# Masking the attention scores on GpSimd ahead of the exponential, and the value product moved within a step

## The chip, the cores and the metric

The kernel runs on one core of a Trainium2 chip, all in float32. The metric is the device time of the whole program in microseconds (us). The core's engines are called TensorE (PE in the profile), VectorE (DVE), ScalarE (ACT), GpSimd (POOL) and SyncE (SP, which issues the DMAs). Each takes its own instructions in order and meets the others by semaphores.

## What is computed

The reference works on x of 16 elements x 256 positions x 128 features: a two-layer transformer, then a mixture of experts, linear attention and the experts again (the "tail"). The change touches only the attention of the transformer:

```python
q, k, v = x @ wq, x @ wk, x @ wv             # 16 heads of 64
k, v = cat(mem_k, k), cat(mem_v, v)          # 32 memory keys ahead: 288 keys
dots = einsum('bhid,bhjd->bhij', q, k) * SCALE
dots = einsum('bhij,hk->bkij', dots, pre)    # heads mixed
dots = where(causal, neg, dots)
vk = top_k(dots, 64)[0][..., -1:]            # the 64th largest score of each row
dots = where(dots < vk, neg, dots)
attn = softmax(dots)
attn = einsum('bhij,hk->bkij', attn, post)   # heads mixed again
out = einsum('bhij,bhjd->bhid', attn, v) ... @ wo + bo
```

A feed-forward block follows, with layer norms ahead of both.

## The kernel before

**Steps.** One step is the attention of one batch element in one layer, and 32 of them are run: a loop of four passes with eight steps each (`STEPS = 8`). Two elements are interleaved, so that while one step's scores are searched, the feed-forward of the element before (`done`) and the projections and scores of the one that comes next (`coming`) are computed beside it. In half of the steps a new element is brought in ("new" in `order`), which needs one layer norm more.

**Tiles.** A step has 32 tiles (`TILES`); tile t holds 8 query positions x 16 heads on 128 partitions and the `width(t) = 8 * (t + 1) + 32` keys that they can see: 40 to 288 columns. For each tile SP gathers the scores into one tile, `pe_mix` mixes the heads, `act_copy` copies the result to `scores(n)` (negated for t < 10, the `low` tiles), GpSimd adds the causal edge (`pool_mask`, 8 columns), and DVE searches the 64 largest (`dve_top`). DVE takes two tiles at a time (t and t + 1, "pair t"): MAX8 finds eight values, MATCH_REPLACE8 strikes them out, up to eight rounds. From t = 10 it first splits a row into the larger and smaller of its halves (four two-input max/min per pair, L688 and L689) so that the first rounds search half the columns; from t = 18 it splits once more (L709, L710). Tiles 0 to 3 have at most 64 keys and need no search.

**Behind the search.** ScalarE exponentiates (`act_exp`) as soon as the largest value is known, while DVE is still searching. At the end of the pair DVE multiplies each tile of exponentials by (score >= threshold), with the row sums accumulated (L724), and inverts the two sums (`dve_inverse`, L644). GpSimd scales the head mixing matrix by the inverse sum (`pool_spost`, L796), TensorE mixes and transposes (`pe_post`, L555), ScalarE copies (`act_probs`).

**Order.** It is written out by hand, for every engine, by t: `MIX_PLAN` says which tiles are mixed at iteration t (four ahead of the search; tiles 0 to 15 of the next step from t = 24 on), `PLAN` which side jobs TensorE does there: the value product over the probabilities (`av1` at 2 and 6, `av0` at 18 and 24), the output products (`wo1` at 10, `wo0` at 28), feed-forward (`turn_ff`, `up` at 14, `down` at 16), `turn_qkv` and `qk` at 20, `dots0` at 22, `dots1` at 26 and 28, and `v`, the projection of the values for the next step, at 30. ScalarE's jobs follow the same plan with a delay of two for av. DVE adds `wo1` and takes statistics for the feed-forward after round r = 24 of pair 14, adds `wo0` after round r = 40 of pair 30, adds `down` ahead of pair 18, and takes the statistics for "new" ahead of pair 18 and for "qkv" ahead of pair 20 (ahead of 18 in a step without "new"). The next step's tiles 0 to 9 get their minima in pairs 28 and 30 (L648).

The score buffers of tiles from t = 12 on are a ring of `XS = 6`; `act_copy` waits until DVE is done with the tile that had the place. The order of GpSimd in iteration t is:

```python
pool_spost(pool, n - 2); pool_spost(pool, n - 1)
for k in mixing(s, t): pool_mask(pool, k)
pool_finish(pool, s, t); pool_prepare(pool, s, t)   # the layer norms
```

## Time and profile before

| | |
|---|---|
| time, three runs | 4967.74 us median (4960.43 to 4977.77) |
| the profiled execution | 4957.73 us, its span 4956.0 us |
| DVE busy | 4123.4 us, 83% |
| PE busy | 3852.0 us, 78% |
| ACT busy | 2073.8 us, 42% |
| POOL busy | 1070.1 us, 22% |
| mean granted clock of TensorE | 0.789 of 2.4 GHz |

The profile is of one execution. Busy time is the union of an engine's instructions, and a busy PE is not PE at its peak, since the ends of matmuls are modelled and their length depends on the granted clock (1.0 or 0.5). A group's row gives its line, engine and operation, the output and inputs with shapes, the count, the busy time and the mean length of one instruction in ns, and then the engine's idle time just ahead of the group with what ended it. "x2" in a row of the timeline is a run of equal instructions merged.

### The profile page before, as it was taken

The page shows a single profiled execution, that of the slowest core. Times are in us where ns is not written, and L with a number is a line of the kernel's source. Part 1 is how long each engine was busy: PE and PEld are TensorE (multiplying, and loading weights), DVE is VectorE, ACT ScalarE, POOL GpSimd, SP SyncE. Part 2 cuts the span into 40 slices and gives each one's busy share as a digit, 9 for nine tenths or more (in the row PEclk, how much of TensorE's full clock was granted, in tenths as well). Part 3 has the DMA queues.
Part 4 walks back from the last instruction along what each step waited for, and adds up shares of the span by engine and source line. Part 5 has one row for each costly group of instructions (what it writes and reads, how often), then busy time and mean ns, then how long its engine had stood idle before and what let it go on. Part 6 is the DMA issues. An engine that isn't in the chain of part 4 may idle for free. (4 is left out here: it accounts for less than half of the span.)

```text
span 4956.0 us, 88313 instructions
## 1 busy us (share of the span) xinstructions
PE 3852.0 (78%) x22038; PEld 2750.9 (56%) x22038; DVE 4123.4 (83%) x24352; ACT 2073.8 (42%) x6762; POOL 1070.1 (22%) x2760
## 2 busy tenths in 40 slices
PE   4787778777777777787777777777778758898688
PEld 3555555555555555455555555555555537765477
DVE  4999999989999999899999998999999832365522
ACT  2444444434444444444444443444444313322133
POOL 1222222212222222222222222222222121011110
PEclk8777777777777778777777886877777759877699
DMA  2111111111111111111111111111111010000000
GB/s 77 25 26 26 26 24 24 24 23 25 24 24 24 25 27 23 24 26 24 26 24 26 25 18 29 25 25 24 26 25 24 14 37 1 1 1 1 1 1 18
DMA packets 176839, 110.41 MB, mean 22 GB/s; under 512 B 74946, under 2 KB 173380, under 8 KB 176324
## 3 DMA queue, kind: packets, MB, share of 16 engines
q1 hardware_dynamic: 176324, 104.64, 11.9%
q8 instruction: 190, 3.11, 0.3%
q14 instruction: 325, 2.66, 0.2%
HBM read 16.52 MB, written 2.10 MB: 4 GB/s over the span
## 5 line engine op out<-in xcount | busy, mean ns | idle before, releaser
L701 DVE MATCH_REPLACE8 left<-top,left 128x112 f32<-128x112 f32 (+16 forms) x4064 | 1026.5, 263 | 0.0
L715 DVE MAX8 top<-left 128x8 f32<-128x104 f32 (+17 forms) x3808 | 870.6, 272 | 3.5
L555 PE MATMUL bank<-spost,e 128*128 128x128 f32 (+15 forms) x2816 | 601.4, 352 | 336.7 <-POOL spost L796 336.7
L796 POOL TENSOR_SCALAR spost<-post,rtotal 128x128 f32<-128x128 f32 x1024 | 430.3, 430 | 1717.3 <-DVE rtotal L644 1248.1
L548 PE MATMUL bank<-gathered,pre 128*128 128x288 f32 (+30 forms) x2048 | 586.4, 408 | 217.1 <-DMA gathered<-dots 183.7
L555 PEld LDWEIGHTS bank<-spost,e 128*128 128x128 f32 (+15 forms) x2816 | 427.2, 209 | 507.3 <-POOL spost L796 392.6
L548 PEld LDWEIGHTS bank<-gathered,pre 128*128 128x128 f32 x2048 | 407.4, 237 | 369.8 <-DMA gathered<-dots 249.6
L715 DVE MAX8 top<-left_again 128x8 f32<-128x92 f32 (+27 forms) x1792 | 535.0, 349 | 0.0
L604 ACT COPY mixed<-bank 128x136 f32<-128x136 f32 (+19 forms) x640 | 202.4, 337 | 778.8 <-PE bank L548 435.3
L625 ACT COPY pT<-bank 128x128 f32<-128x128 f32 (+11 forms) x1536 | 327.2, 263 | 267.3 <-PE bank L555 259.9
L701 DVE MATCH_REPLACE8 left_again<-top,left_again 128x92 f32<-128x92 f32 (+13 forms) x1344 | 413.3, 324 | 0.0
L609 ACT ACTIVATE e<-mixed,nmax 128x136 f32<-128x136 f32 (+19 forms) x640 | 266.5, 465 | 311.6 <-DVE nmax L704 311.2
L443 PE MATMUL bank<-kT,qT 64*128 64x288 f32 (+1 forms) x2112 | 373.6, 472 | 16.7 <-ACT dots L572 14.8
L701 DVE MATCH_VALUE_LOAD left<-top,left 128x8 f32 x4064 | 335.2, 82 | 4.4
L461 PE MATMUL bank<-pT,v 128*64 128x128 f32 x3136 | 335.6, 320 | 3.3 <-PEq L946 3.3
L443 PEld LDWEIGHTS bank<-kT,qT 64*128 64x128 f32 x2112 | 275.3, 228 | 96.1 <-ACT dots L572 52.0
L791 POOL TENSOR_TENSOR mixed<-mixed,causal 128x8 f32<-128x8 f32 x640 | 155.3, 247 | 795.1 <-ACT mixed L604 787.5
L572 ACT COPY dots<-bank 128x288 f32<-128x288 f32 (+1 forms) x1056 | 293.7, 355 | 34.5 <-PE bank L443 27.9
L724 DVE SCALAR_TENSOR_TENSOR e<-mixed,top,e 128x136 f32<-128x136 f32 (+19 forms) x640 | 257.5, 449 | 60.8 <-ACT e L609 60.8
L461 PE MATMUL bank<-pT_short,v 32*64 32x128 f32 x2080 | 261.3, 333 | 0.0
L461 PEld LDWEIGHTS bank<-pT,v 128*64 128x64 f32 x3136 | 188.3, 151 | 100.5 <-issue 98.7
L506 PE MATMUL bank<-xnT,wq 128*128 128x256 f32 x528 | 198.8, 465 | 27.5 <-ACT xnT L575 27.5
(206 smaller groups left out, 6932.8 us busy)
## 6 DMA issues: line engine op xcount, KB each, us to landing
gathered<-dots SPq DMA_DIRECT2D x32, 144.0 KB
gathered<-dots SPq DMA_DIRECT2D x32, 140.0 KB
gathered<-dots SPq DMA_DIRECT2D x32, 136.0 KB
v<-in_mem_v SPq DMA_DIRECT2D x33, 128.0 KB, 2.2
gathered<-dots SPq DMA_DIRECT2D x32, 132.0 KB
gathered<-dots SPq DMA_DIRECT2D x32, 128.0 KB
ew<-in_ew SPq DMA_DIRECT2D x16, 256.0 KB, 5.3
gathered<-dots SPq DMA_DIRECT2D x32, 124.0 KB
```

The lines of the kernel that those rows point to most:

```text
L443: nc.tensor.matmul(bank[:, 0:WI[half]], qT[lo:lo + DH, h // 2, half * P:(half + 1) * P], kT[lo:lo + DH, h // 2, 0:WI[half]], start=True, s ...
L461: last = nc.tensor.matmul(side_bank[b][lo:lo + DH, c * P:(c + 1) * P], v[base(k):base(k) + m, stream, k, h * DH:(h + 1) * DH], pT[half][k] ...
L548: nc.tensor.matmul(mix_bank[k % 2][:, 0:w], pre[:, now[n // TILES], :], gathered[:, k % DR, 0:w], start=True, stop=True).then_inc(s_mix, 1)
L555: last = nc.tensor.matmul(post_bank[n % 2][base(k):base(k) + m, k * P:(k + 1) * P], powers(n)[:, j:j + m], spost[:, n % 2, :], start=True, ...
L572: act.copy(dots[half][:, n, :], bank[:, 0:WI[half]]).then_inc(free, 1)
L604: act.copy(scores(n), mix_bank[k % 2][:, 0:w]).then_inc(s_x, 1)
L609: act.activation(powers(n), scores(n), ACT.Exp, bias=column(nmax, n)).then_inc(s_e, 1)
L625: last = act.copy(pT[half][k][rows, :, at:at + ROWS], post_bank[n % 2][rows, k * P:(k + 1) * P].rearrange("p (h i) -> p h i", i=ROWS))
L701: at[n] = link(dve.match_replace(to, top[:, n % TOPS, r - 8:r], remaining(n, r - 8), TAKEN))
L715: at[n] = link(dve.max(top[:, n % TOPS, r:r + 8], remaining(n, r)))
L724: at[n] = link(dve.scalar_tensor_tensor(out=powers(n), in0=scores(n), scalar=top[:, n % TOPS, c:c + 1], in1=powers(n), op0=ALU.is_le if is ...
L796: pool.tensor_scalar(spost[:, n % 2, :], post[:, now[n // TILES], :], column(rtotal, n), 1.0, ALU.mult, ALU.mult).then_inc(s_spost, 1)
```

## The change

- The tiles that need a search, except t = 30 and 31 (`is_cut`), are no longer masked by DVE behind the exponential. GpSimd computes `below` = (score < threshold) x a large negative number (`pool_below`, one tensor_scalar) and adds it to the scores (`pool_cut`, one tensor_tensor). ScalarE then exponentiates with the row sum accumulated, one iteration later than before.
- The sums are inverted by GpSimd, as a power of -1, at the head of `pool_spost`.
- `top` has eight places instead of four, and the ring of scores eight instead of six; `left_again` is packed into `left`.
- `v`, the projection of the values, moves from t = 30 of the step before to t = 12 of the step itself; its buffer is single, and the memory rows are brought by SP at tile 22 of the step.
- DVE adds `down` and takes the statistics that came ahead of pair 18 and 20 inside these pairs, after round r = 8.
- From t = 6 on, TensorE's post products, ScalarE's copies of them and GpSimd's scaling come at the end of the iteration, behind the side jobs and masks.

The core of the diff:

```diff
-DR, XS, ES, TOPS = 4, 6, 4, 4
...
+def is_cut(n):
+    return TOPK < width(n % TILES) and not is_last(n)
...
+def is_last(n):
+    return n % TILES >= TILES - 2
...
-        plan[30].append(("v", n))
+        plan[12].append(("v", n))
     return plan
-MIX_PLAN, LOW_PLAN = mix_plan(), low_plan()
+MIX_PLAN, LOW_PLAN, POST_PLAN = mix_plan(), low_plan(), post_plan()
+POSTS_FIRST = 4
 FIRST_LOWS = 6
-ADD_WO1, BRING, ADD_DOWN, KMEM, ADD_WO0 = 14, 16, 18, 18, 30
+ADD_WO1, ADD_DOWN, ADD_WO0, QKV_NEW = (14, 24), (18, 8), (30, 40), (20, 8)
+BRING, KMEM, VMEM = 16, 18, 22
 PLAN = side_plan(0)
 ACT_PLAN = side_plan(2)
 FIRST_JOBS = [("turn_qkv", 0)] + [("qk", c) for c in range(NC_H)] + [("dots0", h) for h in range(H)] \
-    + [("v", n) for n in range(6)] + [("dots1", h) for h in range(H)]
+    + [("dots1", h) for h in range(H)]
...
-        v = sb("v", [P, 2, 3, H * DH])
+        v = sb("v", [P, 3, H * DH])
...
         gathered = sb("gathered", [P, DR, J])
         mixed = sb("mixed", [P, XS, J])
         mixed_early = sb("mixed_early", [P, packed(EARLY)])
-        left = sb("left", [P, 2, J])
-        left_again = sb("left_again", [P, 2, J])
+        left = sb("left", [P, 2, J + J // 2])
+        below = sb("below", [P, 2, J])
         top = sb("top", [P, TOPS, TOPK])
         nmax = sb("nmax", [P, TILES])
...
+        minus_one = sb("minus_one", [P, 2])
...
             def sp_vmem(sp, s):
                 emptied(sp, s, ("v", 1))
-                sp.dma_start(v[0:MKV, (s + 1) % 2, 0, :].rearrange("m (h d) -> m h d", h=H),
-                             a["mem_v"][coming[s]].rearrange("h m d -> m h d")).then_inc(s_vmem, 16)
+                sp.dma_start(v[0:MKV, 0, :].rearrange("m (h d) -> m h d", h=H),
+                             a["mem_v"][now[s]].rearrange("h m d -> m h d")).then_inc(s_vmem, 16)
...
             def act_exp(act, n):
+                if is_cut(n):
+                    act.wait_ge(s_cut, cuts(n + 1))
                 if not is_low(n):
                     act.wait_ge(s_nmax, highs(n + 2) // 2 if n % 2 == 0 else highs(n + 1) // 2)
+                    if is_cut(n):
+                        act.activation(powers(n), scores(n), ACT.Exp, bias=column(nmax, n),
+                                       accum_out=column(total, n)).then_inc(s_e, 1)
+                        return
                     act.activation(powers(n), scores(n), ACT.Exp, bias=column(nmax, n)).then_inc(s_e, 1)
                     return
                 act.wait_ge(s_low, lows(n + 1))
-                if width(n % TILES) <= TOPK:
-                    act.activation(powers(n), scores(n), ACT.Exp, bias=column(nmax, n), scale=-1.0,
-                                   accum_out=column(total, n)).then_inc(s_elow, 1)
-                else:
-                    act.activation(powers(n), scores(n), ACT.Exp, bias=column(nmax, n), scale=-1.0) \
-                       .then_inc(s_elow, 1)
+                act.activation(powers(n), scores(n), ACT.Exp, bias=column(nmax, n), scale=-1.0,
+                               accum_out=column(total, n)).then_inc(s_elow, 1)
...
-            def dve_inverse(dve, n):
-                wait(dve, s_spost, n + 2 - TILES)
-                pair = slice(n % TILES, n % TILES + 2)
-                dve.reciprocal(rtotal[:, pair], total[:, pair]).then_inc(s_r, 1)
...
-                rest_again = {n: left_again[:, n % 2, 0:w[n]] for n in again}
-                larger_again = {n: left_again[:, n % 2, 0:w[n] // 2] for n in again}
-                smaller_again = {n: left_again[:, n % 2, w[n] // 2:w[n]] for n in again}
+                larger_again = {n: left[:, n % 2, w[n]:w[n] + w[n] // 2] for n in again}
+                rest_again = {n: left[:, n % 2, w[n] // 2:w[n] + w[n] // 2] for n in again}
...
                 for n in picky:
                     dve.wait_ge(s_masked, mixed_at[n] + 1)
+                    wait(dve, s_thr, cuts(n - 1))
+                    if n >= TOPS and is_cut(n - TOPS):
+                        dve.wait_ge(s_cut, cuts(n - TOPS + 1))
                     if not is_low(n):
                         one, two = scores(n)[:, 0:w[n] // 2], scores(n)[:, w[n] // 2:w[n]]
                         at[n] = link(dve.tensor_tensor(larger[n], one, two, ALU.max))
...
-                        at[n] = link(dve.max(top[:, n % TOPS, r:r + 8], remaining(n, r)))
-                    if t == ADD_WO1 and r == 24:
+                        found = dve.max(top[:, n % TOPS, r:r + 8], remaining(n, r))
+                        if is_cut(n) and r + 8 > cut(n % TILES):
+                            found.then_inc(s_thr, 1)
+                        else:
+                            at[n] = link(found)
+                    if (t, r) == ADD_WO1:
                         dve_finish(dve, s)
-                    if t == ADD_WO0 and r == 40:
+                    if (t, r) == ADD_DOWN:
+                        dve_down(dve, s)
+                    dve_prepare(dve, s, (t, r))
+                    if (t, r) == ADD_WO0:
                         dve_wo(dve, s, 0, s % 2)
                 for n in picky:
+                    if is_cut(n):
+                        continue
                     c = cut(n % TILES)
                     exp_done(dve, n)
                     dve.wait_ge(s_dve, at[n])
-                    at[n] = link(dve.scalar_tensor_tensor(
+                    dve.scalar_tensor_tensor(
                         out=powers(n), in0=scores(n), scalar=top[:, n % TOPS, c:c + 1], in1=powers(n),
-                        op0=ALU.is_le if is_low(n) else ALU.is_ge, op1=ALU.mult, accum_out=column(total, n)))
...
+            def pool_below(pool, n):
+                c = cut(n % TILES)
+                pool.wait_ge(s_thr, cuts(n + 1))
+                wait(pool, s_cut, cuts(n - 1))
+                pool.tensor_scalar(below[:, n % 2, 0:width(n % TILES)], scores(n), top[:, n % TOPS, c:c + 1],
+                                   -MASKED if is_low(n) else MASKED, ALU.is_gt if is_low(n) else ALU.is_lt,
+                                   ALU.mult).then_inc(s_below, 1)
+            def pool_cut(pool, n):
+                pool.wait_ge(s_below, cuts(n + 1))
+                pool.tensor_tensor(scores(n), scores(n), below[:, n % 2, 0:width(n % TILES)], ALU.add) \
+                    .then_inc(s_cut, 1)
             def pool_spost(pool, n):
-                pool.wait_ge(s_r, pairs(n))
+                if n % 2 == 0:
+                    summed(pool, n)
+                    summed(pool, n + 1)
+                    wait(pool, s_spost, n + 2 - TILES)
+                    pair = slice(n % TILES, n % TILES + 2)
+                    pool_link(pool, pool.tensor_tensor(rtotal[:, pair], total[:, pair], minus_one[:, :], ALU.pow))
                 wait(pool, s_post, n - 1)
                 pool.tensor_scalar(spost[:, n % 2, :], post[:, now[n // TILES], :], column(rtotal, n), 1.0,
...
                                      dots[t // HALF][i:i + ROWS, :, 0:width(t)]).then_inc(s_gath[k % DR], 16)
-                        if t == HALF and s > 0:
-                            sp_vmem(sp, s - 1)
-                    if tiles:
-                        sp_vmem(sp, STEPS - 1)
+                        if t == VMEM:
+                            sp_vmem(sp, s)
                     wait(sp, s_vmem, 16 * vmems(STEPS))
...
                         for k in mixing(n // TILES, n % TILES):
                             pe_mix(pe, k)
-                        if n:
-                            pe_post(pe, n - 2)
-                            pe_post(pe, n - 1)
+                        if n % TILES <= POSTS_FIRST:
+                            for k in posting(n // TILES, n % TILES):
+                                pe_post(pe, k)
                         for name, k in PLAN[n % TILES] + PLAN[n % TILES + 1]:
                             pe_side(pe, n // TILES, name, k)
+                        if n % TILES > POSTS_FIRST:
+                            for k in posting(n // TILES, n % TILES):
+                                pe_post(pe, k)
                     pe_post(pe, tiles - 2)
                     pe_post(pe, tiles - 1)
...
-                        if n % TILES != EARLY:
-                            for k in mixing(n // TILES, n % TILES):
-                                act_copy(act, k)
-                        for k in lowering(n // TILES, n % TILES):
-                            act_exp(act, k)
-                        for k in (n, n + 1):
-                            if not is_low(k):
+                        s, t = n // TILES, n % TILES
+                        for k in mixing(s, t):
+                            act_copy(act, k)
+                        for k in lowering(s, t):
+                            if not is_cut(k):
                                 act_exp(act, k)
-                        if n % TILES == EARLY:
-                            for k in mixing(n // TILES, n % TILES):
-                                act_copy(act, k)
-                        late = n % TILES == FIRST_HIGH - 2
-                        for k in range(n - 4 if n % TILES == FIRST_HIGH else n - 2, n):
-                            if k >= 0 and not late:
+                        if t and is_cut(n - 2):
+                            act_exp(act, n - 2)
+                            act_exp(act, n - 1)
+                        if t == TILES - 2:
+                            act_exp(act, n)
+                            act_exp(act, n + 1)
+                        if t <= POSTS_FIRST:
+                            for k in posting(s, t):
                                 act_probs(act, k)
-                        for name, k in ACT_PLAN[n % TILES] + ACT_PLAN[n % TILES + 1]:
-                            act_side(act, n // TILES, name, k)
+                        for name, k in ACT_PLAN[t] + ACT_PLAN[t + 1]:
+                            act_side(act, s, name, k)
+                        if t > POSTS_FIRST:
+                            for k in posting(s, t):
+                                act_probs(act, k)
                     act_probs(act, tiles - 2)
                     act_probs(act, tiles - 1)
...
-                            n = TILES * s + t
-                            if n:
-                                pool_spost(pool, n - 2)
-                                pool_spost(pool, n - 1)
+                            done_now = [TILES * s + k for k in (t - 2, t - 1) if t and is_cut(k)]
+                            if t <= POSTS_FIRST:
+                                for n in posting(s, t):
+                                    pool_spost(pool, n)
+                            for n in done_now:
+                                pool_below(pool, n)
+                            for n in done_now:
+                                pool_cut(pool, n)
+                            pool_finish(pool, s, t)
+                            pool_prepare(pool, s, t)
                             for k in mixing(s, t):
                                 pool_mask(pool, k)
-                            pool_finish(pool, s, t)
-                            pool_prepare(pool, s, t)
+                            if t > POSTS_FIRST:
+                                for n in posting(s, t):
+                                    pool_spost(pool, n)
                     if tiles:
```

## Rows read from the trace of the kernel before

**Rows 1.** The page, first part: busy us, share of the span, instructions.
```profile
PE 3852.0 (78%) x22038; PEld 2750.9 (56%) x22038; DVE 4123.4 (83%) x24352; ACT 2073.8 (42%) x6762; POOL 1070.1 (22%) x2760
```

**Rows 2.** Busy time by stretch; then granted clock, DMA share, GB/s.
```profile
1000.00:1970.00 970.00, 753.52 (x4118) 524.49 (x4116) 926.12 (x5871) 441.04 (x1520) 228.97 (x624) 0.78 0.15 25
...
657.29:670.98 13.69, 10.49 (x44) 7.85 (x44) 11.27 (x63) 8.04 (x33) 2.34 (x8) 0.62 0.14 26
```
(The order is PE, PEld, DVE, ACT, POOL.)

**Rows 3.** Groups of DVE's instructions, whole span.
```profile
L724 DVE SCALAR_TENSOR_TENSOR e<-mixed,top,e 128x136 f32<-128x136 f32 (+19 forms) x640 | 257.5, 449 | 60.8 <-ACT e L609 60.8
...
L644 DVE RECIPROCAL rtotal<-total 128x2 f32<-128x2 f32 x512 | 80.8, 166 | 16.2
```

**Rows 4.** Timeline of DVE, 618 to 728: start us, length us.
```profile
618.20 0.48 DVE L736 BATCH_NORM_STATS2 bst<-z 128x6 f32<-128x128 f32 x2
...
670.02 0.49 DVE L724 SCALAR_TENSOR_TENSOR e<-mixed,top,e 128x264 f32<-128x264 f32 x1 [2.38 <-ACT e L609]
...
671.06 0.28 DVE L688 TENSOR_TENSOR left<-mixed 128x140 f32<-128x140 f32 x1
...
671.50 0.39 DVE L688 TENSOR_TENSOR left<-mixed 128x144 f32<-128x144 f32 x1
...
679.00 0.28 DVE L746 TENSOR_TENSOR z<-z,bank 128x128 f32<-128x128 f32 x1
...
682.01 0.51 DVE L724 SCALAR_TENSOR_TENSOR e<-mixed,top,e 128x280 f32<-128x280 f32 x1
...
683.00 0.34 DVE L644 RECIPROCAL rtotal<-total 128x2 f32<-128x2 f32 x3
683.28 0.38 DVE L693 MAX8 top<-mixed_early 128x8 f32<-128x72 f32 x2
...
684.88 0.29 DVE L724 SCALAR_TENSOR_TENSOR e_early<-mixed_early,top,e_early 128x72 f32<-128x72 f32 x1
...
685.54 0.41 DVE L693 MAX8 top<-mixed_early 128x8 f32<-128x88 f32 x2
...
712.81 0.28 DVE L746 TENSOR_TENSOR z<-z,bank 128x128 f32<-128x128 f32 x1
...
727.65 0.42 DVE L751 TENSOR_TENSOR z<-z,bank 128x256 f32<-128x256 f32 x1 [0.60 <-PE bank L499]
```

**Rows 5.** Timeline of PE in the same step.
```profile
624.17 0.77 PE L506 MATMUL bank<-xnT,wq 128*128 128x256 f32 x1 [0.75 <-ACT xnT L575]
...
675.10 0.48 PE L473 MATMUL bank<-bo,ones 1*128 1x128 f32 x2
...
676.14 1.89 PE L555 MATMUL bank<-spost,e 128*128 128x128 f32 x12
677.96 5.54 PE L515 MATMUL bank<-wv,xnT 128*128 128x512 f32 x12
...
702.65 0.48 PE L473 MATMUL bank<-bo,ones 1*128 1x128 f32 x2
...
717.16 0.66 PE L480 MATMUL bank<-ident,xh 128*128 128x128 f32 x2 [4.16 <-POOL xh L781]
```

**Rows 6.** Timeline of ACT ahead of the last pair's products.
```profile
676.53 1.44 ACT L616 ACTIVATE e_early<-mixed_early,nmax 128x80 f32<-128x80 f32 x5
677.88 0.95 ACT L609 ACTIVATE e<-mixed,nmax 128x280 f32<-128x280 f32 x2
```

**Rows 7.** Groups of POOL's instructions, whole span.
```profile
L796 POOL TENSOR_SCALAR spost<-post,rtotal 128x128 f32<-128x128 f32 x1024 | 430.3, 430 | 1717.3 <-DVE rtotal L644 1248.1 <-PE bank L555 322.0 <-issue 146.3
L791 POOL TENSOR_TENSOR mixed<-mixed,causal 128x8 f32<-128x8 f32 x640 | 155.3, 247 | 795.1 <-ACT mixed L604 787.5 <-PE bank L555 1.0
L781 POOL TENSOR_SCALAR xh<-z,rstd,shift 128x128 f32<-128x128 f32 x132 | 104.0, 794 | 7.2
L1422 POOL TENSOR_TENSOR weigh<-put,score 128x520 f32<-128x520 f32 x64 | 67.9, 1083 | 317.2 <-DVE put L1365 317.2
L778 POOL TENSOR_TENSOR rstd<-vare,minus_half 128x2 f32<-128x2 f32 x83 | 61.0, 734 | 6.9
```

73 lines of the change are left out of this document (41 added, 32 removed).

## The prediction

> **What bounds the kernel now.** I read the page first. Its first part says VectorE (DVE) is busy 83% of the span and TensorE (PE) 78% [rows 1]; over the whole span that leaves the question open, so I went to the busy time by stretch. One pass of the attention loop (eight steps in about 970 us, so 121 us a step) has DVE busy 926 of 970 us and PE 754 at a mean granted clock of 0.78 [rows 2]. DVE bounds the attention, which takes about 3,860 of the 4,956 us; the tail behind it is not touched. The groups of DVE's instructions then say what the change takes away (the masking product at L724, the reciprocal at L644) [rows 3], and the timeline of one step says where DVE stops waiting for itself and begins to wait for others [rows 4 to 6].
>
> **What leaves DVE.** A step has 14 pairs of rows with more than 64 keys (t = 4 to 30). At the end of each, DVE runs two products with an accumulator read each, and a reciprocal. From the first product to the next pair's first instruction that is 0.66 us in the narrowest pair (684.88 to 685.54) and 1.04 us in the widest that the change frees (670.02 to 671.06) [rows 4]. Thirteen pairs are freed (t = 30 keeps its products): 13 x 0.85 = 11.05 us a step. The three reciprocals at the step's start go too (683.00 to 683.28, 0.28 us) [rows 4]. 32 x 11.33 = 363 us. DVE also sat idle 60.8 us for ScalarE's exponentials ahead of L724, nearly all of it in pair 28 (2.38 us in the step shown) [rows 3, 4]; that wait vanishes. Together 424 us: with nothing in their place, the profiled execution's 4957.7 us would become 4534. The new waits of DVE (on its own thresholds and on the mask of eight tiles earlier) fall on work that ended a pair or four pairs before; I cost them at nothing. If GpSimd ran four pairs late they would cost what it is late.
>
> **What GpSimd gets.** 26 tiles a step, 172 columns wide on average, each a compare-and-multiply and an add. The trace has neither. A tensor_scalar of 128 columns with one scalar from memory takes 0.43 us (L796), with two 0.79 (L781); so I bound the compare for 172 columns between 0.43 and 0.79 x 172/128 = 1.07 us, and take 0.5, as its operands are those of L796. The add lies between 0.25 us (8 columns) and 1.08 (520): 0.51 at 172, in line. The power takes 0.73 us for two columns (L778), 16 times a step [rows 7]. Now GpSimd is busy 229 of 970 us, 28 a step [rows 2]; it gets 26 x 1.01 + 12 = 38, or 53 at the high end: 66 to 81 us in a step of about 108. It doesn't become the bound. Its masks, normalisations and post products queue behind the cut, some 2 us into the pair (4 at most), and ScalarE's exponentials come 1 us behind that. Who waits: the post matmuls of TensorE, a few us later than now.
>
> At the head of a pair DVE does four two-input max/min operations while GpSimd works. Where GpSimd's product runs now, one of them takes 0.39 us against 0.28 (671.50 against 671.06) [rows 4], so a collision costs 0.11 us. It is there today and stays; one more in each of ten pairs would be 10 x 32 x 0.11 = 35 us. I charge none in the sum and keep 35 for the range.
>
> **Where TensorE takes it back.** Follow one step in which a new batch element comes in. DVE's statistics for the next projection start at 618.20 (pair 20's start, called zero here). The first qk matmul starts at 624.17, so 5.97 later; from there PE is in a chain: qk, scores, mixing of next step's rows with its gathers, values times probabilities, second scores, output product, whose last matmul ends at 675.58 [rows 5], at 57.4. PE's granted clock in 657.29 to 670.98 is 0.62, with 10.5 of 13.7 us busy [rows 2]: it is at the low level for much of it. DVE adds that output at 679.00 (60.8) and starts the last pair's products at 682.01 (63.8) [rows 4]. So PE is only 3.4 us ahead of DVE there.
>
> After the change DVE loses five tails (0.91 + 0.95 + 0.98 + 1.01 + 1.04, interpolated between the two of [rows 4]) and the idle 2.38 us: 7.3 us. It would reach the add at 53.5 and the products at 56.5. PE's chain starts later: the statistics now come inside pair 20, behind the four max/min, two maxima and two replacements, 1.95 us, so qk at 7.9. Its length is 51.4 us less the 1.9 us of post matmuls (676.14 [rows 5]; 1.9 for the pair, as in its group's twelve records) that now follow the output product: the output is ready at 57.4, and DVE stalls 3.9 us. Then ScalarE: the last exponentials start at 677.88 [rows 6], 53.7 behind qk; the five exponentials of 1.44 us ahead of them go, two of 1.1 come. The first is done 7.9 + 53.7 - 1.44 + 1.1 + 0.5 = 61.8; DVE wants it at 60.4: 1.4 us more. Such a step gives back 5.3 us of its 13. In the steps with no new element the statistics sit at pair 18, and qk waits for ScalarE: exponentials behind the cut (0.9 + 1.0 + 1.0) and two copies, so at about 4.5 instead. The same sum gives a stall of 0.5 and then 1.4 us: 1.9. The last step of a loop pass mixes nothing ahead and has none. 12 x 5.3 + 16 x 1.9 = 94 us.
>
> **The moved edits.** The value product (5.54 us of PE at the high level [rows 5]) leaves the end of the step, where it stood behind the mixing that the last exponentials need and so held nothing on DVE's path, for t = 12. There PE has room: its previous output product ends at 703.13 and DVE takes it at 712.81 [rows 4, 5], 9.7 us ahead, of which faster pairs take 3.6 and the later power 0.5; and the transposes for the feed-forward start 4.35 us later still (717.16 [rows 5]). From the output product's end that leaves 9.7 - 3.6 - 0.5 + 4.3 = 9.9 us for 5.5 of values, 1.5 of mixing with one post pair's rest, 1.3 of post, 0.9 of mixing (my estimates for what is not the values, from records of the same kinds): 0.7 us to spare. So nothing; but at the low clock the 5.5 us become 11, and all 32 steps would pay up to 5.5, 176 us. Its copies (ScalarE) and the memory rows' DMA move along, with pairs of slack. The feed-forward result is added inside pair 18 rather than ahead of it (DVE idles 0.60 us there now, 727.65 [rows 4]): 1.95 us more room, less 1.65 for the shorter pairs 14 and 16, so the stall stays. Eight places for thresholds and eight score buffers take away waits of ScalarE on DVE and cost nothing.
>
> **Sum.** 4957.7 - 424 + 94 = 4628 us for the profiled execution; it lies 10 below the median of the three runs (4967.7), so 4638, and I say 4640.
>
> **Rivals.**
> - *DVE keeps all of it.* PE, with fewer gaps, is granted the high level in the chain; the 10.5 busy us at 0.62 [rows 2] would be 6.5 at 1.0, a gain of 4 us in one stretch alone, and the stalls vanish. 4534 + 10, about 4545. Against it: the gaps in which PE waits for gathers stay.
> - *More comes back.* The values at the low clock, or GpSimd's compare at its dear end, put the feed-forward chain behind DVE: 4640 + 176 = 4816.
> - *Slower than before.* GpSimd's four operations per pair hold the memory ports that DVE's two-input operations need. If each of the four at a pair's head waits for a whole GpSimd operation (2 x 0.43 + 2 x 0.51 = 1.9 us), ten pairs of 32 steps pay 600 us: 5240. It decides from 1.0 us a pair on (330 us in 320 pairs). The trace speaks for 0.11 [rows 4]. The Trainium skill (SBUF — State Buffer, section on the two separate sides) says the pair of ports is an exclusive lock, held for the whole instruction by whichever engine starts first, two-input DVE operations included. By that rule this rival would be the forecast; the measured collision is a quarter of GpSimd's 0.43 us.
> - *The change doesn't do what it says.* The waits for cut and threshold bind in every pair, as ScalarE and GpSimd run in order and one late norm holds all; then DVE idles what it saved: about 4960.
>
> **How the numbers follow.** Forecast 0.50 (4590 to 4700); DVE keeps all 0.20; more comes back 0.21; slower 0.05; no effect 0.04. The range of 8 in 10 takes the forecast's whole, the upper part of the second case and the lower part of the third: 4535 to 4745. 0.3% (15 us) is about what a measurement of this kernel can tell from no change. Faster 0.92, same 0.03, slower 0.05.
>
> **What would show it.** No L724 but two per step and no reciprocal in attention; DVE busy about 360 us less; its idle in attention up, named for PE's output product (z) and for ScalarE's e in pair 30, most in steps with a new element, 3 to 5 us each; GpSimd busy some 2,300 us, the compare near 0.5 us. The prediction is wrong if DVE's max/min at the head of a pair grow by more than 0.2 us, if DVE waits for the mask or the cut, if the feed-forward wait grows from 0.6 to several us, or if PE's clock in the chain is another.

## The result, and the profile after

| | before | after |
|---|---|---|
| time | 4963.32 us median of 5 (4955.52 to 4977.77) | 4991.27 us median of 5 (4990.53 to 5000.82) |
| span of the profiled execution | 4956.0 us | 4995.5 us |
| mean granted clock | 0.789 | 0.769 |

The ratio is 1.0058, 95% interval [1.0041, 1.0074]: 28 us slower, where 4640 and faster was forecast. It is the rival in which DVE idles what it saved.

The page of the changed kernel, its first part (busy us and share of the span), answers to [rows 1]:

```profile
PE 3995.8 (80%) x22026; PEld 2829.4 (57%) x22026; DVE 3857.0 (77%) x22176; ACT 2199.0 (44%) x7588; POOL 2535.8 (51%) x4937
```

DVE has 266 us less work, and PE has 144 us more busy time with no more work. GpSimd's busy time more than doubled. Its costliest groups, from the page (busy us, mean ns of one, then the idle time before them):

```profile
L856 POOL TENSOR_TENSOR rtotal<-total,minus_one 128x2 f32<-128x2 f32 x512 | 390.8, 763 | 446.9 <-ACT e L653 234.4
L841 POOL TENSOR_SCALAR below<-mixed,top 128x136 f32<-128x136 f32 (+8 forms) x576 | 558.9, 982 | 5.7 <-DVE top L754 5.7
L858 POOL TENSOR_SCALAR spost<-post,rtotal 128x128 f32<-128x128 f32 x1024 | 387.6, 389 | 119.9 <-PE bank L596 74.4
L847 POOL TENSOR_TENSOR mixed<-mixed,below 128x136 f32<-128x136 f32 (+8 forms) x576 | 351.8, 631 | 0.0
```

The compare costs 0.98 us on average in the tiles from t = 12 on, and 0.87 us at 176 columns, the dearer half of what the prediction allowed for 172 (0.43 to 1.07); the addition (0.60 us at 176 columns for the 0.51 estimated) and the power are close to the estimates.

What DVE waits for tells more. First the kernel before, then the one after, DVE's waits between 200 and 3900 us (total us, times, longest):

```profile
DVE e L724 <- ACT e L609: 59.3, 43, 2.6
DVE nmax L648 <- POOL mixed_early L791: 48.7, 30, 10.4
DVE z L751 <- PE bank L499: 24.3, 28, 1.7
```

```profile
DVE z L789 <- PE bank L514: 188.7, 31, 7.9
DVE z L794 <- PE bank L540: 118.3, 30, 6.2
DVE nmax L685 <- POOL mixed_early L834: 115.2, 55, 13.3
DVE e L772 <- ACT e L656: 7.0, 28, 0.3
```

The wait for the exponentials is gone, as forecast. In its place stand two waits for TensorE: 6 us per step for the first output product (z, L789) and 4 us for the feed-forward result (L794), and 115 us for the masks of the lowest tiles. The last was a sign of being wrong that the prediction had named: before, DVE waited for these masks only at the start of a pass of the loop; after, it also waits 1.6 to 3.1 us in most steps. It stayed at 95 us or more in every variant of the changed kernel below, and no run took it apart. Over the same 24 steps of both kernels (from one feed-forward add to the one 24 steps later) the table of busy time by stretch gives, first before, then after:

```profile
249.43:3158.48 2909.05, 2263.85 (x12289) 1584.39 (x12290) 2769.83 (x17557) 1325.93 (x4560) 685.58 (x1870) 0.78 0.14 25
```

```profile
254.10:3189.47 2935.37, 2362.82 (x12288) 1635.98 (x12288) 2572.53 (x15924) 1422.99 (x5184) 1787.41 (x3505) 0.76 0.15 24
```

The columns are the stretch, its length, the busy time of PE, PEld, DVE, ACT and POOL, and the granted clock. A step went from 121.2 to 122.3 us. DVE lost 8.2 us of work in it (115.4 to 107.2) and gained 9.3 us of idle time.

**The feed-forward chain.** GpSimd around the statistics of pair 14, which DVE had ready at 600.9 (timeline of after: start, length, instruction, idle time before it):

```profile
601.22 0.72 POOL L856 TENSOR_TENSOR rtotal<-total,minus_one 128x2 f32<-128x2 f32 x1 [0.62 <-ACT e_early L653]
602.03 0.72 POOL L858 TENSOR_SCALAR spost<-post,rtotal 128x128 f32<-128x128 f32 x2
602.73 1.49 POOL L841 TENSOR_SCALAR below<-mixed,top 128x136 f32<-128x136 f32 x2
604.18 0.92 POOL L847 TENSOR_TENSOR mixed<-mixed,below 128x136 f32<-128x136 f32 x2
605.19 0.22 POOL L820 TENSOR_SCALAR vare<-mv 128x2 f32<-128x2 f32 x1
605.49 0.76 POOL L821 TENSOR_TENSOR rstd<-vare,minus_half 128x2 f32<-128x2 f32 x1
606.33 0.22 POOL L822 TENSOR_TENSOR shift<-mv,rstd 128x2 f32<-128x2 f32 x1
606.66 1.57 POOL L824 TENSOR_SCALAR xh<-z,rstd,shift 128x128 f32<-128x128 f32 x2
```

The norm that TensorE waits for begins 4.3 us after its statistics, behind a power, two products and, for 2.4 us of the time, the compares and cuts of a pair. The transposes start at 608.37, and DVE stands idle 4.58 us at 619.26.

**The end of a step.** TensorE of after, the counterpart of [rows 5]:

```profile
684.24 2.58 PE L484 MATMUL bank<-kT,qT 64*128 64x288 f32 x8 [0.70 <-ACT dots L613]
686.75 3.78 PE L513 MATMUL bank<-wo,oT 128*128 128x128 f32 x16
690.46 0.51 PE L514 MATMUL bank<-bo,ones 1*128 1x128 f32 x2
690.90 1.15 PE L596 MATMUL bank<-spost,e 128*128 128x128 f32 x8
691.89 0.70 PE L589 MATMUL bank<-gathered,pre 128*128 128x152 f32 x4
695.62 5.41 PE L596 MATMUL bank<-spost,e 128*128 128x128 f32 x24 [3.03 <-POOL spost L858]
```

The output product, which DVE awaits, is late; then TensorE itself waits 3.03 us for GpSimd's operand of tile 28, and runs the post products of tiles 28 to 31 in one piece of 5.41 us, with the next step's first half behind it.

**The pace of TensorE.** From TensorE's records one can take four points of a step: the end of the feed-forward result (down), the first qk matmul, the ends of the output products of the first half (wo0) and of the second (wo1). They close a ring. Mean us over the 28 steps that prepare a next step in the same pass (the two numbers are for the 12 that bring a new element and the 16 others):

```
                     down to qk    qk to wo0    wo0 to wo1   wo1 to down
before               16.3 / 14.9   50.8 / 51.4  27.1 / 27.3  24.9 / 25.1
after                17.8 / 16.1   53.5 / 54.2  30.1 / 29.9  19.4 / 19.9
norms first          16.4 / 15.9   54.6 / 53.9  30.1 / 30.0  17.4 / 17.2
best (exps ahead)    16.4 / 15.9   53.8 / 54.3  27.2 / 27.5  16.9 / 17.3
```

The piece in which TensorE waits for DVE's search up to pair 14, wo1 to down, did shrink by 5 us, although the value product (5.5 us) moved into it. All three others grew, by 1.3, 2.8 and 2.8 us, wo0 to wo1 although the value product had left it. In qk to wo0 the matmuls are the same in number (about 219), and their busy time rose from 44.2 / 45.3 to 46.1 / 47.0. By function, in the 16 steps: the scores' 64 matmuls took 13.1 us for 11.2, the output product's 18 took 3.7 for 2.4. For the output product the granted clock shows why. In the step of [rows 5], before and then after:

```profile
670.98:675.58 4.60, 4.60 (x31) 3.41 (x27) 4.60 (x29) 2.59 (x9) 1.02 (x2) 0.93 0.06 7
```

```profile
686.00:690.97 4.97, 4.97 (x23) 3.88 (x19) 0.00 (x0) 1.00 (x3) 3.31 (x4) 0.54 0.19 30
```

The clock was near the 2.4 GHz level before (0.93; the sixteen matmuls took 2.05 us) and near the 1.2 GHz level after (0.54, and 3.78 us). In the kernel before, TensorE had worked without a gap since 666.87, 6 us ahead of the output product; in the one after it had waited 0.70 us for ScalarE's copy of scores 2.5 us ahead of it. What sets the level was not tried. The clock does not explain the rest: over the whole of qk to wo0 its mean in these steps is 0.75 / 0.73 before and 0.76 / 0.73 after, so the low level has moved rather than grown there, and why the scores take longer stays open.

### The profile page after: what moved, and what is told of

Same layout as the page of the kernel before. It is cut to its first block and busy times, and to the rows that moved or that the text cites. A ratio compares the mean times of both kernels' runs of the same rounds, so it can differ in the third digit from the quotient of the medians.

```text
span 4995.5 us, 90384 instructions
## 1 busy us (share of the span) xinstructions
PE 3995.8 (80%) x22026; PEld 2829.4 (57%) x22026; DVE 3857.0 (77%) x22176; ACT 2199.0 (44%) x7588; POOL 2535.8 (51%) x4937
## 5 line engine op out<-in xcount | busy, mean ns | idle before, releaser
L740 DVE MATCH_REPLACE8 left<-top,left 128x112 f32<-128x112 f32 (+17 forms) x5408 | 1410.4, 267 | 0.4
L754 DVE MAX8 top<-left 128x8 f32<-128x112 f32 (+18 forms) x5600 | 1369.2, 284 | 3.3
L856 POOL TENSOR_TENSOR rtotal<-total,minus_one 128x2 f32<-128x2 f32 x512 | 390.8, 763 | 446.9 <-ACT e L653 234.4
L841 POOL TENSOR_SCALAR below<-mixed,top 128x136 f32<-128x136 f32 (+8 forms) x576 | 558.9, 982 | 5.7 <-DVE top L754 5.7
L484 PE MATMUL bank<-kT,qT 64*128 64x288 f32 (+1 forms) x2112 | 417.7, 495 | 64.9 <-ACT dots L613 57.4
L858 POOL TENSOR_SCALAR spost<-post,rtotal 128x128 f32<-128x128 f32 x1024 | 387.6, 389 | 119.9 <-PE bank L596 74.4
L740 DVE MATCH_VALUE_LOAD left<-top,left 128x8 f32 x5408 | 403.9, 75 | 6.6 <-DVE mv L782 0.7
L847 POOL TENSOR_TENSOR mixed<-mixed,below 128x136 f32<-128x136 f32 (+8 forms) x576 | 351.8, 631 | 0.0
L513 PE MATMUL bank<-wo,oT 128*128 128x128 f32 x1040 | 224.1, 403 | 77.5 <-ACT oT L607 77.5
L513 PEld LDWEIGHTS bank<-wo,oT 128*128 128x128 f32 x1040 | 208.9, 307 | 108.6 <-issue 75.6
```

The source lines that it names most:

```text
L484: nc.tensor.matmul(bank[:, 0:WI[half]], qT[lo:lo + DH, h // 2, half * P:(half + 1) * P], kT[lo:lo + DH, h // 2, 0:WI[half]], start=True, s ...
L513: nc.tensor.matmul(bank[:, 0:D], oT[:, c, :], wo[:, layer, c, :], start=(c == 0), stop=False)
L740: at[n] = link(dve.match_replace(to, top[:, n % TOPS, r - 8:r], remaining(n, r - 8), TAKEN))
L754: found = dve.max(top[:, n % TOPS, r:r + 8], remaining(n, r))
L841: pool.tensor_scalar(below[:, n % 2, 0:width(n % TILES)], scores(n), top[:, n % TOPS, c:c + 1], -MASKED if is_low(n) else MASKED, ALU.is_g ...
L847: pool.tensor_tensor(scores(n), scores(n), below[:, n % 2, 0:width(n % TILES)], ALU.add) \
```

## The experiments

Each time is a median beside runs of the kernel before on the same chip; the ratio is to that kernel. "After" alone is 1.0058. Several chips were used, on which the kernel before took 4955 to 4966 us; differences in us between two experiments agree with those of their ratios within 6 us.

### GpSimd's norms first

```diff
+                            pool_finish(pool, s, t)
+                            pool_prepare(pool, s, t)
                             for n in done_now:
                                 pool_below(pool, n)
                             for n in done_now:
                                 pool_cut(pool, n)
-                            pool_finish(pool, s, t)
-                            pool_prepare(pool, s, t)
```

On ScalarE, the copy of the transposed norm goes ahead of the exponentials too.

> The changed kernel, but GpSimd does the layer norms of an iteration ahead of the compare and the cut of the pair before, and ScalarE copies the transposed norm ahead of the exponentials that wait for the cut. Theory Q (the norms stand in GpSimd's queue, and the chain behind them is what DVE waits for): the feed-forward norm starts some 2.4 us earlier and the qkv norm some 2.1 us; DVE's wait for the feed-forward result falls from 142 us to about 65, its wait for the output product from 224 to about 180; time 4991 down to about 4880. Theory P (TensorE's own chain from qk to the output product is too long, whatever GpSimd does): the waits move by less than 20 us in all, time 4975 to 4995.

Measured: 4911.36 us (4894.06 to 4923.85), ratio 0.9892 [0.9855, 0.9929]: 80 us less than after, and faster than before. DVE's waits in the same stretch:

```profile
DVE z L789 <- PE bank L514: 193.0, 31, 7.7
DVE nmax L685 <- POOL mixed_early L834: 99.8, 57, 13.2
DVE z L794 <- PE bank L540: 57.9, 31, 2.8
```

The feed-forward wait fell from 118.3 to 57.9; the one for the first output product stayed. So the norms' place in GpSimd's and ScalarE's order (the two were moved together) is one part of the loss, and not the other.

### A narrow mask

```diff
-    pool.tensor_scalar(below[:, n % 2, 0:width(n % TILES)], scores(n), top...
+    pool.tensor_scalar(below[:, n % 2, 0:ROWS], scores(n)[:, 0:ROWS], top...
```

The addition is cut to the same eight columns, so the kernel leaves out the masking of all other columns; every instruction and wait stays.

> The changed kernel, but compare and cut touch only the first 8 columns of each tile, so the masking below the threshold is left out for the rest; every instruction and wait stays. GpSimd loses some 0.65 us per compare and 0.35 us per cut, about 26 us of a step. Theory Q: DVE's wait for the feed-forward result falls below 60 us, for the output product below 150, time about 4820. Theory P: DVE's wait for the output product stays near 200, time 4940 to 4990. A third theory, that GpSimd's accesses slow DVE's two-input operations, expects the max/min at a pair's head to get shorter by 0.1 us or more each on average.

Measured: 4927.85 us (4919.56 to 4941.43), ratio 0.9939 [0.9919, 0.9960]. GpSimd's busy time in the stretch fell from 2251 to 1602 us, the compare to 0.34 us, and that is worth 63 us, less than merely moving the norms. The wait for the first output product did not shrink (218.9 us), nor did qk to wo0 (54.9 / 54.6). So the width of GpSimd's work is a part of the loss, but no larger one than its order.

### Statistics ahead of the pair again

```diff
-                    if (t, r) == ADD_DOWN:
-                        dve_down(dve, s)
-                    dve_prepare(dve, s, (t, r))
...
                         for t in range(0, TILES, 2):
+                            if t == ADD_DOWN[0]:
+                                dve_down(dve, s)
+                            dve_prepare(dve, s, (t, 8))
                             dve_top(dve, s, t)
```

> The changed kernel with the addition of the feed-forward result and the statistics back ahead of pairs 18 and 20 instead of behind round 8. The prediction says that the late statistics cost TensorE's chain 1.95 us in the steps with a new element (12 inner ones, 23 us) and that the addition's later place hides 1.95 us in all 32. Theory P, with the chain binding: 23 us come back there; the addition is fixed by its chain, so 1.95 us of search that now stand behind it are added in each step: 62 us; net 4991 + 40 = 5030. Theory Q says nothing else here.

Measured: 5055.49 us (5042.88 to 5060.42), ratio 1.0182 [1.0151, 1.0212], 64 us slower than after. DVE then waits 192.3 us for the feed-forward result instead of 118.3, and the start of qk gains nothing (down to qk 18.1 / 17.1 for 17.8 / 16.1). The place inside the pair is the better one.

### The value product alone, on the kernel before

```diff
-        plan[30].append(("v", n))
+        plan[12].append(("v", n))
...
-        v = sb("v", [P, 2, 3, H * DH])
+        v = sb("v", [P, 3, H * DH])
```

The memory rows are brought at tile 22 of the step, as in the change.

> The kernel before with nothing changed but the value projection: from iteration 30 of the step before to iteration 12 of the step itself, one buffer, memory rows brought at tile 22. Expected within 15 us of the kernel before (4963): it is off DVE's path at both places. If it disturbs the feed-forward chain at iteration 14, DVE's wait for that result rises from 37 us by up to 5.5 us in each of 32 steps, 176 us; at the old place it may have kept the clock high, which would show as a lower granted clock behind the step's start.

Measured: 5138.10 us (5135.62 to 5147.55), ratio 1.0358 [1.0330, 1.0386]. DVE's longest wait:

```profile
DVE e L726 <- ACT e L611: 181.8, 95, 4.1
```

175 us more, 5.5 us a step. Some 120 of them show at DVE's own product at the end of a pair, which needs ScalarE's exponentials (181.8 us of waiting against 59.3); ScalarE's copies of the values moved too and now stand among these exponentials.

### The value product back, under the new scheme

The same two lines the other way round, on the kernel with the narrow mask, whose smaller `below` makes the room.

> The second experiment's kernel (compare and cut on the first eight columns only, so the rest isn't masked; with the mask's buffer shrunk to match, which makes the room) with the value product back in t = 30 for the next step and with two buffers, as before the change. Compared with the second experiment (4928 us) it costs the move alone under the new scheme. If the move is what fills TensorE's stretch between the output products: wo1 to down rises back to 23 or 25 us but less stands between qk and the next step's pairs; the prediction's price for the move was nothing, within 15 us of 4928. If the move costs as it did alone on the kernel before (175 us, by VectorE waiting for ScalarE): about 4760. If the move helps here, as it takes 5.5 us out of the chain before the last exponentials: up to 100 us slower, 5030.

Measured: 4947.75 us (4925.99 to 4954.25), ratio 0.9972 [0.9960, 0.9983], against 0.9939 with the product at t = 12. Under the new scheme the move costs nothing, as the prediction had it; it may even bring some 15 us. One edit costs 175 us in the kernel before and nothing in this one.

### The lowest tiles masked by DVE

```diff
 def is_cut(n):
-    return TOPK < width(n % TILES) and not is_last(n)
+    return n % TILES >= LOW and not is_last(n)
```

> The kernel after, but the tiles with fewer than ten rows of keys (t below 10) are masked and summed by VectorE again, as before the change; GpSimd compares and cuts only t = 10 to 29. Same computation. Theory R (at the start of a step ScalarE's exponential, GpSimd's power and post product, and GpSimd's compare and cut of the next short pair follow each other in a ring that the short pairs are too quick to hide, and the second output product comes late by it): the stretch from the first to the second output product falls from 30.0 to about 27.2 us, as before the change, and the time by 32 x 2.8 = 90 us less the VectorE work that returns in the start of the step where it had time to spare: about 4910 us. Rival P2 (that stretch is long because the last post matmuls stand in one run behind the exponentials in TensorE's own order): unchanged at 30, and the time rises by what VectorE gets back, to 5000 or above.

Measured: 4942.95 us (4912.20 to 4975.15), ratio 0.9964 [0.9940, 0.9989]. The stretch from wo0 to wo1 fell to 27.7 / 27.0, as theory R had it: at the step's start GpSimd's compare and cut do hold up the products behind them. But half of the gain was given back, partly as DVE now waits 44.1 us for exponentials (7.0 in after). Rival P2 was to be tested from the other side too, with the post matmuls ahead of the side jobs up to t = 10. In that order the engines wait for each other in a circle, so there is no time for it.

### Both of these together

> The kernel of e6 with GpSimd's norms ahead of its compares and cuts, as in the first experiment, and ScalarE's copies of the transposed norm ahead of its exponentials. Same computation. If the two delays are separate ones of one ring, the gains add: e6's gain and 80 us, about 4830 us. If they are the same slack counted twice (TensorE's stretch from qk to the first output product, 54 us, then sets the pace), it stays at the first experiment's 4911 within 20 us.

Measured: 4933.03 us (4922.12 to 4948.28), ratio 0.9946 [0.9919, 0.9972]. The gains do not add: this is no better than the norms alone. wo0 to wo1 is 28.4 / 27.0, but wo1 to down is 19.9 / 20.5 (17.4 / 17.2 with the norms alone). What one piece gained another gave back.

### The query projection twice

```diff
+                nc.tensor.matmul(bank[:, 0:T], wq[:, layer, c * P:(c + 1) * P], xnT[:, MKV:J], start=True, stop=True)
                 nc.tensor.matmul(bank[:, 0:T], wq[:, layer, c * P:(c + 1) * P], xnT[:, MKV:J], start=True, stop=True)
```

On the kernel with the norms first, and on the kernel before.

> The first experiment's kernel with each of the 16 query projections of a step done twice into the same bank (same output), which adds 16 of the 32 matmuls that take 9.1 us there: 4.6 us in TensorE's run from qk to the first output product. Theory P (that run sets the pace after the change): the whole of it, 32 x 4.6 = 146 us, about 5055. If VectorE's other work or GpSimd set it: less than a third of that, under 4960.

> The kernel before with the same 16 repeated projections. Same output. If VectorE paced it and TensorE's output product came about 3 us ahead of need, as the prediction said: 4.6 - 3.4 = 1.2 us a step, about 4963 + 38 = 5000. If TensorE's ring already set the pace before the change: all of it, about 5105.

Measured: 5010.01 us (5005.76 to 5021.72), ratio 1.0102 [1.0081, 1.0122], 99 us more than the 4911.36 without; and on the kernel before 5066.54 us (5061.27 to 5085.75), ratio 1.0231 [1.0202, 1.0261], 111 us more than the 4955.44 of the same chip. The repeated matmuls lengthened the qk part by 3.4 to 3.8 us in both, some 111 and 116 us in 32 steps (the 4.6 us of the expectation were too much). So in the kernel before, work added to TensorE between qk and the output product came through almost in full. This is the result that overturns the prediction's first conclusion, that DVE bounds the attention: DVE was busy 95% of the attention, and yet its work was not alone in setting the time. DVE's wait for exponentials grew from 59.3 to 144.2 us there; its wait for the output product did not, so the profile's wait at z was no measure of TensorE's slack. DVE's waits in the kernel before with the repeated projections:

```profile
DVE e L725 <- ACT e L610: 144.2, 96, 2.8
DVE z L752 <- PE bank L499: 19.9, 22, 1.4
DVE z L747 <- PE bank L473: 0.6, 2, 0.3
```

The last row is the first output product. The counterpart, work added to DVE alone, was not run, so how much slack DVE itself had is not shown.

### The add of the first output product, later

```diff
+LATE_WO0 = (4, 8)
...
-                    if (t, r) == ADD_WO0:
+                    if (t, r) == ADD_WO0 and s == STEPS - 1:
                         dve_wo(dve, s, 0, s % 2)
+                    if (t, r) == LATE_WO0 and s > 0:
+                        dve_wo(dve, s - 1, 0, (s - 1) % 2)
```

> The first experiment's kernel (GpSimd's norms first), and VectorE adds the first output product inside pair 4 of the next step instead of in pair 30, where it stood idle 7 us for it. Same computation. Theory P (TensorE's run from qk to the first output product, 54 us, sets the pace of a step wherever VectorE takes its result, so the idle time only moves to another wait): 4911 within 15 us. Rival P3 (it is VectorE's stop at that place that costs, because everything behind it on VectorE, the last products above all, starts late, and TensorE's posts and second half with it): VectorE finishes pair 30 earlier by up to 7 us, and the step shortens by 3 to 5 us: 4911 - 28 x 4 = about 4800.

Measured: 4907.38 us (4901.31 to 4915.47), ratio 0.9899 [0.9876, 0.9922], no change. DVE's waits:

```profile
DVE e L775 <- ACT e L657: 182.4, 28, 8.2
DVE nmax L686 <- POOL mixed_early L837: 100.6, 57, 13.3
DVE z L797 <- PE bank L541: 54.8, 31, 4.3
DVE z L792 <- PE bank L515: 21.1, 3, 7.1
```

The idle time moved as a whole from the first output product (193.0 to 21.1 us) to e (7.0 to 182.4). ScalarE's timeline in that kernel says what is behind it:

```profile
675.12 0.88 ACT L669 COPY pT<-bank 128x128 f32<-128x128 f32 x4 [3.71 <-PE bank L597]
675.89 0.50 ACT L646 COPY mixed<-bank 128x152 f32<-128x152 f32 x2
676.29 0.52 ACT L654 ACTIVATE e<-mixed,nmax 128x264 f32<-128x264 f32 x1
...
677.30 0.94 ACT L657 ACTIVATE e<-mixed,nmax 128x280 f32<-128x280 f32 x2
```

The last exponentials stand behind the copies of tiles 26 and 27, for which ScalarE waits 3.71 us on TensorE's post products; those stand behind the output product. So the ring is: output product, post product of 26, its copy, exponentials of 28 to 31, DVE's last two products, GpSimd's operands, post products of 28 to 31, next step.

### The last exponentials ahead of those copies

```diff
-DR, XS, ES, TOPS = 4, 8, 4, 8
+DR, XS, ES, TOPS = 4, 8, 6, 8
...
-                        if t == TILES - 2:
-                            act_exp(act, n)
-                            act_exp(act, n + 1)
...
+                        if t == TILES - 4:
+                            for k in range(n, n + 4):
+                                act_exp(act, k)
                         if t > POSTS_FIRST:
                             for k in posting(s, t):
                                 act_probs(act, k)
```

On the kernel with the late add, and then with the add back in pair 30.

> The kernel with VectorE's add of the first output product moved to the next step's pair 4 (and GpSimd's norms first), and besides it ScalarE exponentiates tiles 28 to 31 ahead of the copies of tiles 26 and 27, for which it waits 3.7 us on TensorE; six buffers for exponentials instead of four make that free of a race. Same computation. Theory P with the ring named (qk, scores, output product, post matmul of 26 on TensorE, its copy on ScalarE, last exponentials, VectorE's last products, post matmuls of 30, and through these the next step): VectorE's wait for e (182 us in the kernel without this edit) falls under 30 us, TensorE's 3.0 us wait for the post operand of tile 28 falls, and the time to 4907 - 32 x 3 to 5 us = 4750 to 4810. If TensorE's own work sets the pace alone (busy or at the low clock all round), the idle time moves again, to VectorE's second output product or the statistics: 4907 within 15 us.

> The same with VectorE's add back in pair 30. Same computation. VectorE then still stops for the output product of TensorE (7 us), so the exponentials are early for nothing: 4911 within 15 us, if the add's place and the exponentials' place are two locks on the same door. If the exponentials alone decide: as the kernel with both.

Measured: 4837.32 us (4824.39 to 4842.14), ratio 0.9749 [0.9718, 0.9781], the fastest kernel of this study; and 4862.74 us (4858.66 to 4865.08), ratio 0.9799 [0.9767, 0.9831]. The first brings 70 us over the kernel without the edit, and wo0 to wo1 falls from 29.7 / 30.2 to 27.2 / 27.5. ScalarE and TensorE in it:

```profile
652.91 0.52 ACT L654 ACTIVATE e<-mixed,nmax 128x264 f32<-128x264 f32 x1 [1.37 <-POOL mixed L850]
```

```profile
658.67 3.60 PE L597 MATMUL bank<-spost,e 128*128 128x128 f32 x22 [1.81 <-POOL spost L861]
```

In after, TensorE's wait for the post operand was 3.03 us and is 1.81 here, and the post products take 3.60 us for 22 against 5.41 for 24. DVE's wait for e halved (182.4 to 86.6) but did not fall under the 30 expected. Most of the gain, 48 of 74 us, comes also with the add in pair 30, where DVE stands idle 7 us for the output product as before: so that idle time, the largest single wait in the profile, cost only some 25 us in this kernel.

### The same edits without the norms

> The kernel after with the two edits of the step's end alone (VectorE's add in pair 4, ScalarE's last exponentials ahead), and GpSimd's norms again behind its compares and cuts. Same computation. If the feed-forward chain and the step's end are two parts of one ring and add up: the 74 us that these edits brought on the first experiment come here too, 4991 - 74 = 4917. If the norms' delay gives VectorE the slack in which the step's end hides: 4991 less 30 at most, 4960 or above.

Measured: 4943.04 us (4935.09 to 4948.36), ratio 0.9958 [0.9942, 0.9974], 48 us less than after, between the two expectations. The two parts bring 80 and 48 us alone and 154 together, more than their sum. So they are not two separate delays; that each hides a part of the other's gain, as both lie on one ring, is the likely reading.

### Four tiles masked by DVE at the end

```diff
 def is_last(n):
-    return n % TILES >= TILES - 2
+    return n % TILES >= TILES - 4
```

On the fastest kernel; ScalarE exponentiates tiles 28 and 29 at the head of iteration 28.

> The best kernel so far (norms first, add in pair 4, exponentials ahead) with tiles 28 and 29 masked and summed by VectorE too, as tiles 30 and 31 are, so that ScalarE's last four exponentials wait for no compare or cut of GpSimd. Same computation. If what is left of VectorE's wait for e (86.6 us, 3.75 in the step shown) is GpSimd's cut of tiles 28 and 29 (four operations of about 1 us each), it falls under 30 us; VectorE pays two products more, 32 x 1.1 = 35 us, in time it had idle: 4837 - 30 to 60, about 4790. If TensorE's post of tile 26 or its work at the low clock is what ends last there: 4837 within 15 us, or up to 35 us slower.

Measured: 5026.76 us (5011.32 to 5035.59), ratio 1.0138 [1.0099, 1.0177]: 190 us slower, far from either expectation. DVE in pair 28, and ScalarE at the same time:

```profile
668.05 0.77 DVE L755 MAX8 top<-left 128x8 f32<-128x264 f32 x2
677.76 0.49 DVE L775 SCALAR_TENSOR_TENSOR e<-mixed,top,e 128x264 f32<-128x264 f32 x1 [8.94 <-ACT e L657]
```

```profile
673.69 0.27 ACT L646 COPY mixed<-bank 128x136 f32<-128x136 f32 x1 [2.06 <-PE bank L590]
677.22 0.92 ACT L657 ACTIVATE e<-mixed,nmax 128x264 f32<-128x264 f32 x2
```

DVE ended the search at 668.8 and stood 8.94 us. Its product needs exponentials that ScalarE issues behind the copies of the next step's scores, and those wait for gathers. This is where the change has its worth: a product at a pair's end ties DVE to ScalarE's order, and GpSimd's mask unties it.

## Why the prediction was wrong

- **What bounds the kernel: wrong, and the step that failed.** "DVE bounds the attention" was read from 926 of 970 us busy. TensorE's ring was as tight: some 3.6 us of extra matmuls a step cost 111 us (3.5 a step) on the kernel before.
- **What leaves DVE: right in the work removed, the net mis-sized.** Expected 363 us. By the records' starts, products and reciprocals fell by 11.0 us a step (11.3 expected), but the net is 8.2, or 32 x 8.2 = 262 us. Of the 2.8 between them 2.0 are contention (below); the other 0.8 are spread over the search and stand there with the narrow mask too. The wait for exponentials vanished, as forecast.
- **What GpSimd gets: the compare in the dearer half of its bounds** (0.87 us at 176 columns for the 0.5 taken), the rest nearly right. "Who waits: the post matmuls" left out who else queues there: the norms, at nothing in the sum, cost 80 us. The prediction had named them as queued behind the cut, and had priced their delay only under a rival.
- **Contention: nothing charged, about 2 us a step found.** DVE's eight two-input max and min a pair took 13.8 us of a step before and 15.8 after; with the mask on eight columns 13.1. The mean of L688 and its successor L727 went from 260 to 300 ns. That average hides two cases. GpSimd, masking tiles 26 and 27, and DVE at the head of pair 30, in after:

```profile
673.82 2.24 POOL L841 TENSOR_SCALAR below<-mixed,top 128x248 f32<-128x248 f32 x2
676.02 1.45 POOL L847 TENSOR_TENSOR mixed<-mixed,below 128x248 f32<-128x248 f32 x2
```

```profile
676.41 0.48 DVE L727 TENSOR_TENSOR left<-mixed 128x140 f32<-128x140 f32 x1
676.81 0.82 DVE L728 TENSOR_TENSOR left<-mixed 128x140 f32<-128x140 f32 x1
677.56 0.30 DVE L727 TENSOR_TENSOR left<-mixed 128x144 f32<-128x144 f32 x1
```

  The two additions end at 676.73 and 677.47, and each of DVE's first two operations ends 0.16 us behind one of them; the third, free of them, takes 0.30 us. From 200 to 3900 us, 190 of DVE's max and min began with more than 0.3 us of an addition (of the tiles from t = 12 on) still to run. 172 ended behind its end; the 190 took 0.57 us on average. Of the 133 that began so within a compare none did, and they took 0.30; the longest of them, 18 begun right at a compare's start, took 0.42 to 0.54 and still ended 0.45 us or more ahead of its end. The Trainium skill (SBUF — State Buffer, the section on the two separate sides) has the pair of ports locked for the whole instruction. For GpSimd's addition of two tensors the trace agrees, with the 172 of 190; for its compare it does not, with the 0 of 133. As it is mainly the additions that block, and only when they meet a max or min, the slow rival's 1.9 us a pair became 0.1 at the head of a pair (0.77 to 0.87 us on average). Whether these 2 us a step cost time was not tested by themselves.
- **Where TensorE takes it back: the term that was mis-sized most.** 94 us were expected. DVE's idle time grew by 9.3 us a step instead, 298 us in 32 steps, although its wait for exponentials had gone. The forecast measured TensorE's lead at one place, DVE's add (3.4 us), and moved qk by the statistics' new place alone. In the step shown qk came 10 us after pair 20's start for the 7.9 forecast, as the norm began 2.1 us behind its statistics, after GpSimd's compare and cut; the chain took 53.9 us for the 49.5 forecast, as the output product ran at the low level (clock 0.54) and as many matmuls stand in the chain as before (219), since a post pair is still ahead of the output product wherever it is put. DVE's wait was 5.94 us there for the 3.9 forecast, and it was 5 to 8 us in the steps with no new element too, where 0.5 was forecast.
- **The moved edits.** The value product at nothing was right under the new scheme (the pair of runs at 0.9939 and 0.9972). "So the stall stays" was wrong: the feed-forward stall grew from 1.1 to 4.3 us a step on average. "T0 to wo1 only 0.5 us later" was wrong too: from pair 0 to the second output product's end it took 25.9 us for 20.1.
- **The rivals.** "The change doesn't do what it says", at 0.04, came closest: DVE idles what it saved. But its mechanism was not the one named. The waits for cut and threshold do not bind (neither stands among DVE's waits); most of the idle time is for TensorE, the rest for the lowest tiles' masks.

What stays open: why TensorE's clock is lower at the output product after the change, why the scores take longer, what the wait for the masks costs, and what the fastest kernel's remaining ring, 117.2 us a step with DVE busy 106.7 of them, would need.

## What to carry to other kernels

A busy share of 95% does not show that an engine sets the pace: lengthen the other engine's chain by a known amount, and see how much comes through. When work moves to an in-order engine, list everything that stands behind it there and what chain each item feeds; here moving the norms in the order (80 us) brought more than cutting GpSimd's busy time by more than a quarter (63 us). And the largest wait in a profile may be worth little, since idle time in a ring moves to the next wait when it is removed.

## What the runs showed of the hardware

- GpSimd's compare with a scalar from memory grows with its width: 0.54 us for 72 columns, 0.72 for 128, 0.87 for 176, 1.20 for 272. The addition of two tensors takes 0.34, 0.60 and 0.76 us at 72, 176 and 272. The same compare on 8 columns took 0.34 us.
- A two-input max or min of DVE that begins while GpSimd adds two tensors ends some 0.16 us behind the addition (0.48 and 0.82 us in the rows above, for 0.30 undisturbed); beside GpSimd's compare it took 0.30 us on average.
- The same sixteen matmuls of the output product took 2.05 us in a stretch with a clock of 0.93 and 3.78 us in one with 0.54.
